# Normed rows transposed by DMA, a rearranged start, and scores in one piece

## What was changed

The normed rows are split into a high part (a tile of its own, `xnh`) and a low part (over the float32 rows) before the transposing, and eight DMA transposes per block, four to each half of the columns, put them where they are read; ScalarE issues those of the first block, the queue of SyncE all others. The order of key and query steps becomes first halves, then second halves. Weight loading is taken apart from the splitting of weights. Block 0's second half of values and block 1's keys and queries go between the pieces of block 0's attention, and block 1's rows are transposed there. Keys of two blocks lie side by side for each head pair, so that in every second block the scores of a tile are one product with 384 keys. The preparation of the second layer's weights starts one block later. The mask is packed into 256 columns.

```diff
@@ -59,6 +59,11 @@
         self.ops.append((lambda e: e.dma_start(out=out, in_=in_), ctr.sem, 16))
         return (ctr, ctr.v)
 
+    def turn(self, ctr, out, in_):
+        ctr.v += 16
+        self.ops.append((lambda e: e.dma_start_transpose(out=out, in_=in_), ctr.sem, 16))
+        return (ctr, ctr.v)
+
     def emit(self, eng):
         for fn, sem, n in self.ops:
             if fn is None:
@@ -194,7 +202,15 @@
                 st["t"] = ln_rstd(LN_X, 2, st["t"])
 
             def app(i):
-                tok["xn"] = ln_apply(halves[i], halves[i], LN_X, i, st["t"])
+                t = ln_apply(halves[i], halves[i], LN_X, i, st["t"])
+                hi = xnh[:, i * 1024:(i + 1) * 1024]
+                lo = x_sb[:].bitcast(BF16)[:, i * 2048:i * 2048 + 1024]
+                ac.wait(t, *tok.get("xt_done", ()))
+                th = ac.inc(lambda e: e.activation(hi, halves[i], AF.Copy))
+                dv.wait(th)
+                tl = dv.inc(lambda e: e.scalar_tensor_tensor(
+                    lo, halves[i], 1.0, hi, op0=ALU.mult, op1=ALU.subtract))
+                tok["xn", i] = (th, tl)
 
             return [lambda: stat(0), lambda: stat(1), rstd, lambda: app(0), lambda: app(1)]
 
@@ -202,26 +218,20 @@
         qbf = q_sb[:].bitcast(BF16)
         xts = [(xth, xtl), (qbf[:, 0:2048], qbf[:, 2048:4096])]
 
-        def xt_fill(f, par, waits):
-            dsth, dstl = xts[par]
-            b = TB[f % 2]
-            pe.wait(tok["xn"], t_const, *bfree[b])
+        def xt_half(h, par, waits, q):
+
+            xlo = x_sb[:].bitcast(BF16)
+            q.wait(*waits, *tok["xn", 0], *tok["xn", 1])
             t = None
-            for i in range(4):
-                kc, tt = 2 * f + i // 2, i % 2
-                t = pe.inc(lambda e, i=i, kc=kc, tt=tt, b=b: e.transpose(
-                    bank[b][:, i * 128:(i + 1) * 128],
-                    x_sb[:, tt * 1024 + kc * 128:tt * 1024 + (kc + 1) * 128], eye[:]))
-            dh = dsth[:, f * 512:(f + 1) * 512]
-            dl = dstl[:, f * 512:(f + 1) * 512]
-            ac.wait(t, *waits)
-            th = ac.inc(lambda e, b=b: e.activation(dh, bank[b][:], AF.Copy))
-            dv.wait(th, *waits)
-            tl = dv.inc(lambda e, b=b: e.scalar_tensor_tensor(
-                dl, bank[b][:], 1.0, dh, op0=ALU.mult, op1=ALU.subtract))
-            bfree[b] = (tl,)
-            tok["xt", par, f] = (th, tl)
-            tok["xt_pe"] = t
+            for tt in range(2):
+                for dst, src in zip(xts[par], (xnh[:, tt * 1024 + h * 512:tt * 1024 + (h + 1) * 512],
+                                               xlo[:, tt * 2048 + h * 512:tt * 2048 + (h + 1) * 512])):
+                    out = dst[:, h * 1024:(h + 1) * 1024].rearrange(
+                        "p (k t) -> p k t", t=256)[:, :, tt * 128:(tt + 1) * 128]
+                    t = q.turn(c_xt[par][h], out, src)
+            tok["xt", par, h] = (t,)
+            if h == 1:
+                tok["xt_done"] = tok["xt", par, 0] + tok["xt", par, 1]
 
 
         def three(hi_a, lo_a, hi_b, lo_b):
@@ -254,10 +264,15 @@
 
             return [lambda: step(0), lambda: step(1)]
 
+        def kq_both(g, m):
+            k, q = kq_steps(g, m, 0), kq_steps(g, m, 1)
+            return [k[0], q[0], k[1], q[1]]
+
         def kq_out(g, m, which, b, t):
             ac.wait(t, tok.get(("s", g - 1, m)))
             if which == 0:
-                dst = k_sb[:, (g % 2) * 2048 + m * 256:(g % 2) * 2048 + (m + 1) * 256]
+                o = m * 512 + (g % 2) * 256
+                dst = k_sb[:, o:o + 256]
                 sc = 1.0
             else:
                 dst = q_sb[:, m * 256:(m + 1) * 256]
@@ -274,7 +289,7 @@
                 if k2 == 0:
                     st["b"] = (dense_bank(), dense_bank())
                     pe.wait(*tok["w", 2], *bfree[st["b"][0]], *bfree[st["b"][1]])
-                pe.wait(*tok["xt", 0, k2])
+                pe.wait(*tok["xt", 0, k2 // 2])
                 last = [None, None]
                 for kc in (2 * k2, 2 * k2 + 1):
                     for tt in range(2):
@@ -370,16 +385,18 @@
             pe.wait(tok["kq", 0, g, hp], tok["kq", 1, g, hp], *bfree[sbk[0]], *bfree[sbk[1]])
 
             pieces = []
-            nprev = 0 if j0 else (2 - qs) * 128
-            if nprev:
-                pieces.append((0, nprev, (g - 1) % 2, qs * 128))
             k0 = 256 - qs * 128
-            pieces.append((max(k0, c0), 384, g % 2, max(k0, c0) - k0))
+            if not j0 and g % 2 == 1:
+                pieces.append((0, 384, 0, qs * 128))
+            else:
+                if not j0:
+                    pieces.append((0, k0, (g - 1) % 2, qs * 128))
+                pieces.append((max(k0, c0), 384, g % 2, max(k0, c0) - k0))
             t = None
             for n, (a, b, buf, tk) in enumerate(pieces):
                 for e2 in range(2):
                     lq = q_sb[64 * e2:64 * e2 + 64, hp * 256 + qs * 128:hp * 256 + qs * 128 + 128]
-                    o = buf * 2048 + hp * 256 + tk
+                    o = hp * 512 + buf * 256 + tk
                     rk = k_sb[64 * e2:64 * e2 + 64, o:o + b - a]
                     t = pe.inc(lambda e, sb=sbk[e2], a=a, b=b, lq=lq, rk=rk: e.matmul(
                         bank[sb][:, a:b], lq, rk, start=True, stop=True))
@@ -479,15 +496,17 @@
             tok["ao", g] = (th, tl)
 
 
-        def weight_chunk(which, c, stage, ctr, waits):
+        def weight_load(which, c, stage, ctr, waits=()):
             src = w_d[which][c * 256:(c + 1) * 256, :].rearrange("(a p) d -> p a d", p=128)
             sp.wait(*waits)
-            t = sp.dma(ctr, stage.rearrange("p (a d) -> p a d", d=D), src)
+            tok["wl", which, c] = sp.dma(ctr, stage.rearrange("p (a d) -> p a d", d=D), src)
+
+        def weight_pair(which, c, stage, waits=()):
             dh = wreg[which][:, c * 2048:(c + 1) * 2048]
             dl = wreg[which][:, 8192 + c * 2048:8192 + (c + 1) * 2048]
-            ac.wait(t)
+            ac.wait(tok["wl", which, c], *waits)
             th = ac.inc(lambda e: e.activation(dh, stage, AF.Copy))
-            dv.wait(t, th)
+            dv.wait(tok["wl", which, c], th, *waits)
             tl = dv.inc(lambda e: e.scalar_tensor_tensor(
                 dl, stage, 1.0, dh, op0=ALU.mult, op1=ALU.subtract))
             tok["wc", which, c] = (th, tl)
@@ -647,56 +666,79 @@
 
 
         load_x(x_d, 0)
-        f32o = wreg[3][:].bitcast(F32)
-        stages = [(f32o[:, i * 2048:(i + 1) * 2048], c_w[i]) for i in range(4)]
-        for n, which in enumerate((0, 1, 2)):
-            for c in range(4):
-                if n == 0 and c == 1:
-                    for f in ln_x():
-                        f()
-                    for f in range(4):
-                        xt_fill(f, 0, ())
-                tok["stage", c] = weight_chunk(which, c, *stages[c], [tok.get(("stage", c))])
-        load_x(x_d, 1, [tok["xt_pe"]])
+        f32o, f32w = wreg[3][:].bitcast(F32), wreg[2][:].bitcast(F32)
+        st_a = [(f32o[:, i * 2048:(i + 1) * 2048], c_w[i]) for i in range(4)]
+        st_b = [(f32w[:, i * 2048:(i + 1) * 2048], c_wb[i]) for i in range(4)]
+        for c in range(4):
+            weight_load(0, c, *st_a[c])
+        for c in range(4):
+            weight_load(1, c, *st_b[c])
+        for f in ln_x():
+            f()
+        for h in range(2):
+            xt_half(h, 0, (), ac)
+        load_x(x_d, 1, tok["xt_done"])
+        for c in range(4):
+            weight_pair(0, c, st_a[c][0])
+            weight_load(2, c, *st_a[c], tok["wc", 0, c])
+        for c in range(4):
+            weight_pair(1, c, st_b[c][0])
         first_kq(0)
+        if NB > 1:
+            for f in ln_x():
+                f()
+
+        st_o = [(r_sb[:], c_w[4]), (v_sb[:, 2048:4096], c_w[5])]
+        for c in range(2):
+            weight_load(3, c, *st_o[c])
+        for c in range(2):
+            weight_pair(2, c, st_a[c][0], tok["w", 1])
         first_kq(1)
-        for s in v_steps(0, 0):
-            s()
-        for s in v_steps(0, 1):
-            s()
-        stages = [(r_sb[:], c_w[4]), (k_sb[:, 2048:4096], c_w[5])]
-        for c in range(4):
-            tok["wo_st", c % 2] = weight_chunk(3, c, *stages[c % 2],
-                                               [tok.get(("wo_st", c % 2)),
-                                                *(tok["stage", i] for i in range(4))])
-        tok["wo_stage"] = tok["w", 3][1]
-        later = []
+        for c in range(2, 4):
+            weight_pair(2, c, st_a[c][0], tok["w", 1])
+        steps = v_steps(0, 0)
+        run(steps, 2)
         scores(0, 0, 0)
         scores(0, 0, 1)
-        later += ln_x()
+        run(steps, 2)
+        later = []
+
+        def wo_pair(c):
+            tl = weight_pair(3, c, st_o[c % 2][0], [x for i in range(4) for x in tok["wc", 2, i]])
+            tok["wo_hi"], tok["wo_stage"] = tok["w", 3]
+
+        later += [lambda: wo_pair(0), lambda: wo_pair(1)]
```

(88 more changed lines are left out.)

## The program it belongs to

```python
# attention layer (x: 16 x 2048 x 1024, float32; 16 heads of 64; window 256)
y = layernorm(x) @ {wq, wk, wv}.T                 # per block of 256 rows and per head
k2, v2 = concat(previous block, this block)       # 512 keys for 256 queries
scores = einsum('bhjqd,bhjkd->bhjqk', q, k2) / 8
scores = where((ki >= qi + 1) & (ki <= qi + 256) & key exists, scores, -big)
out = einsum('bhjqk,bhjkd->bhjqd', softmax(scores), v2) @ wo.T
x = x + layernorm(out)
# second layer
h = layernorm(x)
real = h @ cos(theta + theta_noise)
imag = h @ sin(phi + phi_noise)
x = x + layernorm(sqrt(real * real + imag * imag))
```

## Where the time went without the edit

| | before |
|---|---|
| time, median of 3 runs | 2805.05 us |
| the profiled execution's own time | 2803.77 us |
| its span, slowest core | 2802.2 us |
| TensorE busy | 2659.2 us (95%) |
| VectorE, ScalarE, GpSimd busy | 1210.0, 888.0, 535.9 us |
| mean share of DMA engines in the queue of loads and stores | 15.9% |
| TensorE transposes of normed rows (L212), wait for the first rows | 26.1 us |
| softmax transposes (L425) waiting for the low part of the rows (xtl, L220) | 19.2 us, 33 times |
| granted clock of TensorE, mean of the core | 0.983 |

### Profiler output for the unedited kernel

How to read it: one execution, slowest core, us unless ns; L and a number is a source line. 1 busy time by engine, 2 the same in 40 slices (tenths; PEclk the granted TensorE clock), 3 DMA queues, 4 the chain that set the end, 5 groups by cost and what they waited for, 6 DMA issues and landing times.

```text
span 2802.2 us, 48314 instructions; the slowest of 8 cores (2793.1 to 2802.2 us)
## 1 busy us (share of the span) xinstructions
PE 2659.2 (95%) x17903; PEld 1666.7 (59%) x18080; DVE 1210.0 (43%) x2560; ACT 888.0 (32%) x2086; POOL 535.9 (19%) x676
## 2 busy tenths in 40 slices
PE   5689999999999999999999999999988999999998
PEld 4465757666675757667575766667544444444443
DVE  4344444444454544344444444444443333333332
ACT  4243434333342434333233333333332222222221
POOL 0012221212222222221212121221221111111111
PEclk8789999999999999999999999999998999999999
DMA  7120211112020211101001010101311212212211
GB/s 234 42 76 21 72 46 46 46 46 68 31 82 16 79 46 46 46 9 39 15 33 46 1 46 1 46 9 39 135 39 68 91 54 82 83 60 83 79 57 46
DMA packets 42455, 154.45 MB, mean 55 GB/s; under 512 B 4592, under 2 KB 4720, under 8 KB 41712
## 3 DMA queue, kind: packets, MB, share of 16 engines
q1 hardware_dynamic: 42224, 151.34, 15.9%
HBM read 109.38 MB, written 41.94 MB: 54 GB/s over the span
## 4 chain that ended last, share of the span: by engine, by line
PE 89%; DMA 3%; DVE 3%; ACT 2%; issue 2%; SPq 0%; POOL 0%; POOLq 0%; DVEq 0%; ACTq 0%
PE pb L602 23%; PE pb L247 21%; PE pb L321 12%; PE pb L287 12%; PE pb L384 7%; PE pb L461 6%; PE pb L425 5%; PE pb L212 2%; DMA r_sb<-thb 1%; PE pb L511 1%; DVE stats L158 0%; DVE xtl L220 0%; ACT xth L218 0%; DVE wreg L491 0%; DMA wreg<-wkT 0%
## 5 line engine op out<-in xcount | busy, mean ns | idle before, releaser
L247 PE MATMUL pb<-xth,wreg 128*128 128x256 bf16 x3840 | 679.6, 273 | 8.7 <-ACT q_sb L265 6.8
L413 POOL TENSOR_SCALAR p_sb<-p_sb,stats 128x384 f32<-128x384 f32 (+2 forms) x512 | 328.6, 654 | 1453.4 <-DVE stats L409 643.1
L247 PE MATMUL pb<-xtl,wreg 128*128 128x256 bf16 x1920 | 523.3, 273 | 0.0
L404 ACT ACTIVATE p_sb<-pb,stats 128x384 f32<-128x384 f32 (+2 forms) x512 | 286.8, 561 | 707.2 <-DVE stats L401 691.1
L247 PEld LDWEIGHTS pb<-xth,wreg 128*128 128x128 bf16 x3840 | 375.2, 98 | 87.6 <-issue 40.1
L399 DVE TENSOR_TENSOR pb<-pb,mask_s 128x256 f32<-128x256 f32 (+1 forms) x512 | 210.0, 410 | 305.6 <-PE pb L384 305.4
L602 PE MATMUL pb<-wreg,q_sb 128*128 128x512 bf16 x1503 | 335.2, 379 | 2.4 <-DVE q_sb L220 0.7
L321 PE MATMUL pb<-wreg,aoh 128*128 128x512 bf16 x988 | 300.6, 380 | 13.2 <-ACT pt_sb L431 4.6
L287 PE MATMUL pb<-wreg,xth 128*128 128x512 bf16 x976 | 294.5, 379 | 11.3 <-issue 5.1
L602 PE MATMUL pb<-wreg,xth 128*128 128x512 bf16 x1000 | 303.8, 379 | 1.3 <-issue 0.3
L401 DVE TENSOR_REDUCE stats<-pb 128x1 f32<-128x384 f32 (+2 forms) x512 | 272.8, 533 | 53.9 <-DVE pb L399 1.5
(11 more groups left out here) (61 smaller groups left out, 2516.1 us busy)
## 6 DMA issues: line engine op xcount, KB each, us to landing
x_sb<-x SPq DMA_DIRECT2D x64, 512.0 KB, 4.9
r_sb<-x SPq DMA_DIRECT2D x32, 512.0 KB, 6.3
x<-r_sb SPq DMA_DIRECT2D x32, 512.0 KB, 2.6
wreg<-x SPq DMA_DIRECT2D x32, 512.0 KB, 6.2
y<-wreg SPq DMA_DIRECT2D x32, 512.0 KB, 2.7
trig<-o_sb SPq DMA_DIRECT2D x32, 256.0 KB, 3.1
wreg<-trig SPq DMA_DIRECT2D x4, 2048.0 KB, 19.9
wreg<-wkT SPq DMA_DIRECT2D x4, 1024.0 KB, 13.2
```

The lines of the kernel that those rows point to most:

```text
L247: e.matmul(bank[b][:, 0:256], a, r, start=s, stop=z)
L404: texp = ac.inc(lambda e, e2=e2, pu=pu, sc=sc: e.activation(pu, sc, AF.Exp, bias=stats[:, col + e2:col + e2 + 1], scale=1.0, accum_out=sta ...
L413: tok["p", e2, qs] = po.inc(lambda e, e2=e2, pu=pu: e.tensor_scalar(pu, pu, stats[:, col + 4 + e2:col + 5 + e2], 1.0, op0=ALU.mult, op1=AL ...
```

## Forecast, written ahead of the run

The prediction took TensorE, busy 95% of the span, to bound the kernel except at the start. Its sum was 2805 - 120 (gross gain) + 35 (late rows, exposure set between none and 4 us) = 2720 us, range 2660 to 2825.

## On the chip

Run time went up by 1.7%.

The kernel became slower: 2851.05 us (median of the executions in which no die was disturbed; all times below leave disturbed ones out) against 2803.54 us, a ratio of 1.0171, 95% interval [1.0148, 1.0194]. The forecast was 2720 us and a range of 2660 to 2825 us. The time lies outside that range, and it moved the other way; "within 2%", where it fell, had been given a chance of 0.26.

The account below looks back on a forecast made before the run.

Parts of the forecast that it names:

- the start: First 160 us, TensorE idle 63.5 us: norm first, eight weight loads at once and denser work were to save 35 to 40 us.
- the transposes leaving TensorE: Line 212, 2% of the chain of waits: all of it was to leave TensorE, some 56 us.
- one-piece scores: Scores in every second block: saving the fixed costs of 256 matmuls, perhaps 8 us.
- The wait for the rows: Second half of rows in attention: 4 to 5 us exposed in each of 14 blocks, 60 us; 35 in the sum.
- the softmax transposes: Their waits for the same banks as line 212's transposes, 19.2 us, were to go with those transposes.

## Afterwards

### Why the prediction was wrong

It forecast 2720 us from 2805: some 120 us gained at the start, by the transposes leaving TensorE and by one-piece scores, and 35 us lost on rows that land late. The kernel took 2851.

**The main cause.** The DMA transposes, with the split into high and low parts that they need, cost more than the TensorE transposes that they replaced: with all rows transposed by TensorE again, and the rest of the change kept, the kernel took 2787 us, 64 us less. The largest single part is the issuing. Each of eight transposes per block holds the queue of SyncE for 1.27 us, and they begin behind a store that waits for GpSimd, so that TensorE waited 54.3 us for rows; plain copies of the same size at the same place, which issue in 0.65 us, brought that to 19.0 us and the whole kernel to 2790 us. In the 14 full blocks of attention behind the first the parts add up: 1774.1 us with TensorE's transposes, less 25 us of transposes, plus 33 us for the split (measured by adding it alone), plus 50.5 us for the slow issues (1829.8 us against 1779.3 with plain copies) make 1832 us, and 1829.8 us were measured. Outside these blocks the losses and gains of the DMA transposes nearly cancel: 20 us lost at the start and 6 in the block of attention that is last, 22 us gained in the second pass.

**The wait for the rows** was foreseen for the second half of a block's rows alone, at 4 to 5 us in each of 14 blocks, 60 us, and entered the sum at 35. It measured 54.3 us, but it fell mainly on the first half: that was late in all 112 cases of 14 blocks on eight cores, by 2.7 to 4.4 us, the second in 60. The prediction took the transposes to start as soon as the old rows had been read, and a half to take twice a plain load, 9.8 us. Both steps failed. In one block read row by row the first issue came 5.36 us after the old rows had been read, behind the store, and the half then took 6.37 us: four issues, and a landing of 2.5 us. That the total came near the 60 us is luck. The Trainium skill (DMA: Bandwidth & Descriptors, "Rules for kernel authors") says to issue a DMA early, compute, and wait for it late; the traces agree, since in the second pass, where rows are issued a block ahead, a block fell from 43.2 to 41.4 us.

**The price of the stalls was left out.** The sum took a stall to cost its own length. The granted clock fell to half in the attention blocks for 34 to 79 us, by core, where it had never fallen before; with plain copies it was 3 to 17 us. If that work takes half the time at full clock, it is 17 to 39 us on top of the waits, on the median core 20 us for 41 us of half clock.

**The split before the DMA was left out.** The DMA transposes here move bfloat16, so the high and low parts are made before them: the copies moved from behind the transposes to the last-but-one head pair (`s` = 6), in ScalarE's queue ahead of the evictions of keys and queries. The values then waited 31.9 us, 15 times about 2.1 us. The split added alone to the kernel with TensorE's transposes brought 32.5 us of the same wait; with the new order of steps and no split it was 0.8 us.

**The new order of key and query steps was taken as free.** It cost 20 us: 2787 us with it, 2767 us with the old order, rows by TensorE in both. With DMA transposes the old order was not run. Keys and queries finish 1.3 us apart, and both dense banks then wait for evictions at once; it shows where ScalarE has other work.

**The start** was forecast at 35 to 40 us. Without DMA transposes it was that: block 0 ended at 190.7 us instead of 230.0. With them it ended at 210.6, only 19 us earlier. ScalarE issued the first eight transposes itself beside the weight loads, and they held its queue from 22.34 to 38.19 us:

```profile
25.18 5.03 ACTq L64 DMA_TRANSPOSE xth<-xnh  x1
30.23 1.56 ACTq L64 DMA_TRANSPOSE xtl<-x_sb  x1
...
36.89 1.30 ACTq L64 DMA_TRANSPOSE xtl<-x_sb  x1
38.29 12.71 ACT L508 ACTIVATE wreg<-wreg 128x2048 bf16<-128x2048 f32 x7 [17.36 <-issue]
```

In this timeline of ScalarE after the change, the splitting of the first weights (L508) starts at 38.29 us, and the first projection waited for it until 42.8 us; with TensorE's transposes it began at 26.1 us. Transposing itself is not what held ScalarE: plain copies in their place kept its queue from 21.89 to 36.26 us, and block 0 still ended at 205.2 us.

**One-piece scores** (one product with 384 keys in place of two with 128 and 256) were put at 8 us, a price that no row gave, and brought none. The chain of the kernel after has the same time for a block with one piece (x4) and one with two (x8):

```profile
199.65 0.85 PE pb L401 x4
...
333.03 0.85 PE pb L401 x8
```

**What was right:** the transposes left TensorE and gave 1.8 us a block, seen plainly in the second pass, and the softmax transposes no longer waited for their banks (19.2 us before).

Still open: how a stall and the half clock behind it divide in a single block, since they were never separated; and what the kernel would take with the old order of steps under DMA transposes, with the transposes issued ahead of the store, or with DMA transposes in the second pass alone, the one place where they gained. None of these was run.

### What to carry to other kernels

Price a DMA by what it holds in the issuing queue, times the number of issues in a row, and by what stands ahead of it there, before you price its landing. A transfer whose result is wanted a block later can afford its issues; one wanted within some us can't. Look at what a new producer needs first: a copy that moves to another stage can stand ahead of somebody's eviction in its engine's queue, as the split did here. A stall of a dense TensorE stage can cost more than its length, so look for half clock right behind it; and when parts of a change are tied together, price each one, also those that only prepare another.

### What the runs showed of the hardware

- Issuing a DMA transpose of 128x512 bfloat16 within SBUF took 1.27 us of SyncE's queue, a plain copy of the same size into the same places 0.65 us, other plain loads and stores of 256 and 512 KB 0.33 to 0.45 us (medians). From SyncE's queue the transposes landed 2.5 us after the start of their issue, the copies in their place after 2.3 to 2.4 us. On ScalarE's queue, beside weight loads, transposes took 1.3 to 5.03 us to issue and plain copies 0.66 to 5.01 us.
- The granted clock fell to half speed after waits of 2 to 4 us in a stage that else kept TensorE full, a single wait of 1.95 us among them; it did not fall after each such wait, but 8 to 17 times by core in blocks 1 to 14.
- In float32, one product with 384 columns took as long as two with 128 and 256: 0.85 us for a pair of heads either way.
